# Two fold banks, additions first in layers 0 and 1, split register loads, and moved node steps in layer 2 of a four-layer graph network

## The chip, the cores and the metric

The kernel runs on one core of one Trainium2 chip. The metric is device microseconds of one execution. The kernel before took 5033.61 us (median of 3 runs, 5026.01 to 5036.93). One execution of it was also profiled: it took 5043.4 us, and its span in the trace, from the first to the last instruction, is 5041.5 us.

## The reference, cut to what matters

There are 6250 nodes with 256 features each and 106250 edges, sorted by their destination. Each of four layers gathers a row per edge, works on it, and sums the rows by destination node. Then it does dense work on the nodes and writes the table that the next layer gathers from.

```python
h = relu(layernorm(x)); x = x + L0(h)      # edges sorted by dst
h = relu(layernorm(x)); x = x + L1(h)
h = relu(layernorm(x)); x = x + L2(h)
h = relu(layernorm(x)); x = x + L3(h)

# L0: n = segment_sum(edge_weight[:, None] * h[src], dst)
#     out = leaky(h @ W1.T + b1 + (n + n * h) @ W2.T + b2); out / max(|out|, eps)
# L1: relu(h @ W1.T + segment_sum((h @ W2.T)[src], dst))
# L2: e = relu(raw @ W_e1.T + b_e1) @ W_e2.T + b_e2
#     edge = (e * (clip(polarity, 0, 1) + 0.01)) @ W_le.T + b_le
#     aggr = segment_sum(relu(h[src] + edge), dst)
#     g = (h + aggr) @ W_g1.T + b_g1
#     relu(layernorm(g) * ln_g + ln_b) @ W_g2.T + b_g2
# L3: r = silu(silu(silu(rbf @ M1) @ M2) @ M3); tpw = r @ M4
#     messages from tpw, (h @ W_up)[src] and edge_sh; segment_sum over dst
#     A = sums @ W_lin; B = polynomial in A; out = B @ WB + h @ Wsc, normalised over all nodes
```

## The kernel before, in words

**Tiles.** Edges lie in tiles of 128. An iteration takes 17 tiles, in six groups (`GROUPS`, sizes 3, 3, 3, 3, 3, 2, numbered 0 to 5). A layer has 49 iterations, and there are also 49 blocks of 128 nodes, so each iteration carries the dense work of about one block. The layers follow each other, and each engine runs its own program. They meet at semaphores.

**One group of edges.** GpSimd issues one indirect DMA per tile (L553), which gathers 128 rows into `rows`. It may refill a group only when TensorE has summed that group of the iteration before (`summed`). VectorE builds `hot`, a 0/1 matrix of edges against a window of 32 nodes (L1083; in layer 0 times the edge weight, L1090). TensorE multiplies it with the rows into `ps_sum` (`pe_sum`, L623; in layer 3 L627 and L632). ScalarE copies the result to `parts` (L1518). TensorE adds the three partial sums and turns them into `ps_fold` (`pe_fold`, L644). VectorE adds `ps_fold` to the accumulator `acc` (`ve_add`, L1109) at a column that it read into a register. TensorE folds a group only when the addition of the group before is done (semaphore `added`), since there is one `ps_fold`.

**The column registers.** `load_starts` (L1352, L1354) reads six window starts of the iteration from `base_i` into six registers of VectorE: four in the first load, two in the second. Both stand in group 0.

**Order in a group, layers 0 and 1.** VectorE: `hot` of two groups ahead, register loads (group 0 only), low half of the small network (`ve_r3_lo`, L1138, group 3), `ve_early_lo` (L1123, group 4), `node(2k)`, the addition of group k-2, `node(2k+1)`, copies of z out of PSUM (L1132, group 5). TensorE: a matmul of the small network (L669, groups 0 to 2), `node(2k)`, filler matmuls (`pe_keep_warm`, L904: four a group in layer 0, two in layer 1), sum k, fold k-1, `node(2k+1)`. In group 5 it computes the three z tiles of layer 2's `EARLY` groups, which are kept in DRAM.

**Node steps.** `node(p)` runs those steps of a block whose position is p, and for the block before those of position p + 12. The lists `PE_PARTS`, `ACT_PARTS` and that in `ve_parts` give the positions. So position 15 of VectorE means `node(3)` of the next iteration. In layer 2 the chain of a block is: `ve_sums_in` writes `q_t` (position 7, L1191) and clears `acc` (L1198); `pe_node_a` (8); `ve_first` (9); the layer norm (`ve_layer_norm`, 11); `pe_turn_y` (12); ScalarE's `act_y_t` (13, L1587); `pe_second` (14); `ve_second` (15); `ve_stats` (16, L1208, L1211); `act_root` (17); `ve_scale` (18); `act_h` (19, L1610); `pe_turn` (20); `act_h_t` (21); `pe_up` (22); `act_up` (23).

**Layer 2's edges.** For groups 0, 2, 3 and 5, TensorE computes a (`pe_a`, L680) and one z tile per edge tile (`pe_z`: L685 and six of L687 to L689). ScalarE turns a into a rounded and a full copy (L1522, L1523, four passes), VectorE takes their difference (`ve_r_lo`, L1117). `ve_msg` (L1154) adds z to the rows and ScalarE applies the relu (L1561). The order of TensorE in this layer is written out by hand in `pe_edges_2`.

**Layer 3's edges.** TensorE makes `tpw` (L733, L734), VectorE multiplies it with the rows (`ve_u`, L1170 to L1172) and keeps a ring of three groups.

Of the kernel before, what the change touches and what calls it, by code (L numbers as in the profile page):

```python
# [36 lines left out]
ADDED_LATE = ((-2,), (), (-1,), (1,), (), (3,))  # L37
# [31 lines left out]
def build(nc, io, n_nodes, n_edges):  # L69
# [7 lines left out]
    with ExitStack() as ctx:  # L77
# [115 lines left out]
        ps_acc = ps_fold[:, :, 0:WIN]  # L193
# [442 lines left out]
        def pe_fold(pe, it, k, w, nw):  # L636
# [5 lines left out]
            pe.wait_ge(added, g + NG * nw)  # L642
            for c in range(2):
                mm = pe.matmul(ps_acc[:, c, :], parts[0:n * WIN, k % 2, c * P:(c + 1) * P], stacked[0:n * WIN, :],  # L644
                               start=True, stop=True, skip_group_check=True)
# [143 lines left out]
        def pe_turn(pe, l, b):  # L789
# [11 lines left out]
        def pe_edges(pe, l, it, nw, node, first):  # L801
            i = it - layer_its[l][0]
            if nw > 1:
                for k in range(NG):
# [17 lines left out]
            for k in range(NG):  # L822
# [10 lines left out]
                if l == 3:  # L833
                    pe_fold_behind(pe, it, k, 2, first)
                node(2 * k)
                if l < 2:
# [3 lines left out]
                    pe_fold_behind(pe, it, k, 1, first)  # L840
# [66 lines left out]
        def pe_close(pe, l):  # L907
            last = layer_its[l][1] - 1
            if l >= 2:
                pe_fold(pe, last, NG - 2, 0, 1)  # L910
                pe_sum(pe, l, last, NG - 1, 0, 1)
            pe_fold(pe, last, NG - 1, 0, 1)

        def run_layer(eng, l, nw, edges, parts, close=None):
# [29 lines left out]
            else:  # L944
# [5 lines left out]
                for _, part in parts:  # L950
# [189 lines left out]
        def ve_msg(ve, i, it, k):  # L1140
# [878 lines left out]
```

## Time and profile before

| | |
|---|---|
| median of 3 runs | 5033.61 us |
| profiled execution | 5043.4 us |
| its span | 5041.5 us |
| TensorE busy, of the span | 4352.1 us, 86% |
| GpSimd busy | 3277.7 us, 65% |
| VectorE busy | 2823.7 us, 56% |
| ScalarE busy | 2159.2 us, 43% |
| mean granted TensorE clock | 0.89 |

The shares are means over four layers with different limits, so they are read layer by layer below. An iteration holds 17 gathers: a count of gathers in a stretch, divided by 17, gives the iterations in it.

### The profile page before, as it was taken

Reading aid. Unit: us, or ns where it says so; the run is one execution under the profiler, and the core shown is the slowest. Engines: PE = TensorE matmul, PEld = TensorE weight load, DVE = VectorE, ACT = ScalarE, POOL = GpSimd, SP = SyncE. Lnnn points to the kernel's source line nnn. Section 1 sums busy time; section 2 is a strip of 40 time slices with the busy share of each in tenths; the row PEclk is TensorE's granted clock in tenths of the full one; section 3 lists DMA queues with packets and bytes.
Section 4 is the critical chain, followed back from the end, with each engine's and each line's share of the span. In section 5 each row is a group of like instructions: output and inputs, shape, how many; then the busy total and the mean of one; then the engine's idle time right before and its main releaser. Section 6 shows DMA issues by size and latency. Waiting matters only on the chain.

```text
span 5041.5 us, 116615 instructions
## 1 busy us (share of the span) xinstructions
PE 4352.1 (86%) x29963; PEld 2830.1 (56%) x29963; DVE 2823.7 (56%) x7953; ACT 2159.2 (43%) x4605; POOL 3277.7 (65%) x3346
## 2 busy tenths in 40 slices
PE   2889899989799999998899999999978888888883
PEld 1444444444455555555566666666656666666662
DVE  5344444444333333333566666666657888888886
ACT  2455555555455555554555555555541111111110
POOL 0777766676577777776666666666637767667761
PEclk7889989999898999998899999999988888888886
DMA  5555555555466666665555555555535555555552
GB/s 192 152 156 160 155 154 156 153 161 155 137 189 191 185 190 188 189 188 168 161 150 148 153 154 151 150 151 154 152 107 154 153 151 149 147 153 152 149 149 77
DMA packets 498849, 791.98 MB, mean 157 GB/s; under 512 B 157173, under 2 KB 366454, under 8 KB 498678
## 3 DMA queue, kind: packets, MB, share of 16 engines
q0 software_dynamic: 159936, 436.95, 30.8%
q1 hardware_dynamic: 199094, 181.07, 12.2%
q10 hardware_dynamic: 139776, 173.47, 10.5%
q8 instruction: 18, 0.29, 0.0%
q14 instruction: 25, 0.20, 0.0%
HBM read 636.96 MB, written 154.14 MB: 157 GB/s over the span
## 4 chain that ended last, share of the span: by engine, by line
PE 58%; issue 12%; DVE 10%; POOL 8%; DMA 5%; DVEq 3%; ACT 3%; SPq 1%; ACTq 0%; POOLq 0%
POOL rows L553 8%; PE ps_fold L644 7%; PE ps_sum L623 7%; PE ps_edge L904 5%; PE ps_edge L669 4%; PE ps_node L569 4%; PE ps_edge L680 3%; PE ps_edge L688 3%; PE ps_edge L689 3%; PE ps_edge L685 3%; PE ps_edge L687 3%; PE ps_node L570 3%; DMA rows<-table,idx 3%; PE ps_sum L632 3%; PE ps_sum L627 2%
## 5 line engine op out<-in xcount | busy, mean ns | idle before, releaser
L553 POOL DMA_INDIRECT rows<-table,idx x3332 | 3275.3, 983 | 1579.5 <-issue 1045.9
L1518 ACT COPY parts<-ps_sum 96x256 f32<-96x256 f32 (+1 forms) x1176 | 429.0, 365 | 1647.7 <-PE ps_sum L632 987.6
L644 PEld LDWEIGHTS ps_fold<-stacked,parts 96*128 96x128 f32 (+1 forms) x4704 | 654.3, 200 | 572.7 <-issue 379.1
L644 PE MATMUL ps_fold<-stacked,parts 96*128 96x32 f32 (+1 forms) x4704 | 744.0, 282 | 232.2 <-DVE acc L1109 208.8
L1109 DVE TENSOR_TENSOR acc<-acc,ps_fold 128x64 f32 x1176 | 258.4, 220 | 741.3 <-PE ps_fold L644 641.6
L623 PE MATMUL ps_sum<-rows,hot 128*32 128x256 f32 x4998 | 585.7, 410 | 24.0 <-DMA rows<-table,idx 22.7
L669 PE MATMUL ps_edge<-arena,m_sums 128*128 128x384 f32 (+1 forms) x882 | 431.7, 603 | 52.7 <-DMA arena<-in_rbf 52.3
L904 PE MATMUL ps_edge<-zeros,ident 128*128 128x512 bf16 x1470 | 459.0, 427 | 0.0
L1154 DVE SCALAR_TENSOR_TENSOR rows<-ps_edge,ew,rows 128x256 f32<-128x256 f32 x539 | 260.8, 484 | 322.8 <-PE ps_edge L689 311.5
L1561 ACT ACTIVATE rows<-rows 128x768 f32<-128x768 f32 (+1 forms) x294 | 237.6, 808 | 376.5 <-DVE rows L1154 376.5
L623 PEld LDWEIGHTS ps_sum<-rows,hot 128*32 128x32 f32 x4998 | 135.6, 111 | 324.0 <-issue 274.0
L1083 DVE TENSOR_TENSOR hot<-iota,rel 128x96 f32<-128x96 f32 (+1 forms) x1176 | 292.1, 255 | 39.5 <-PE ps_sum L632 14.7
L733 PE MATMUL ps_edge<-m_hi,r_sb 128*128 128x256 f32 x833 | 268.3, 347 | 51.9 <-DVE arena L1172 47.2
L689 PE MATMUL ps_edge<-wc_hi,split 128*128 128x256 f32 x1078 | 303.4, 281 | 0.0
L688 PE MATMUL ps_edge<-wc_lo,split 128*128 128x256 f32 x1078 | 303.3, 281 | 0.0
L687 PE MATMUL ps_edge<-wc_hi,split 128*128 128x256 f32 x1078 | 303.0, 281 | 0.0
L632 PE MATMUL ps_sum<-arena 128*32 128x128 f32 x4998 | 288.7, 308 | 0.0
L685 PE MATMUL ps_edge<-bc,ones 128*128 128x256 f32 x833 | 284.4, 341 | 0.6 <-DVE split L1117 0.6
L1502 ACT ACTIVATE arena<-ps_edge 128x384 f32<-128x384 f32 x441 | 214.8, 491 | 161.1 <-PE ps_edge L669 159.4
L904 PEld LDWEIGHTS ps_edge<-zeros,ident 128*128 128x128 bf16 x1470 | 139.4, 106 | 248.4 <-issue 174.2
L632 PEld LDWEIGHTS ps_sum<-arena 128*32 128x32 f32 x4998 | 228.8, 124 | 72.7 <-issue 21.2
L1522 ACT ACTIVATE split<-ps_edge,be 128x384 fp32r<-128x384 f32 (+1 forms) x394 | 217.7, 552 | 117.2 <-PE ps_edge L680 115.9
(199 smaller groups left out, 7821.3 us busy)
## 6 DMA issues: line engine op xcount, KB each, us to landing
r<-arena ACTq DMA_DIRECT2D x294, 192.0 KB
r_sb<-r SPq DMA_DIRECT2D x294, 192.0 KB
rows<-table,idx POOLq DMA_INDIRECT x3332
zg<-zg_stage ACTq DMA_DIRECT2D x98, 384.0 KB
early_sb<-zg SPq DMA_DIRECT2D x98, 384.0 KB, 4.7
arena<-in_raw SPq DMA_DIRECT2D x296, 96.0 KB
h_t_in<-h_t ACTq DMA_DIRECT2D x196, 128.0 KB
early_sb<-in_raw SPq DMA_DIRECT2D x196, 96.0 KB
```

The costliest lines, as they stand in the source:

```text
L553: pool.indirect_dma_start(rows[:, t, :], None, table[l], bass.IndirectOffsetOnAxis(ap=idx[:, t:t + 1], axis=0)).then_inc(rows_in[k], 16)
L623: mm = pe.matmul(part(j), hot[:, t0 + j, :], rows[:, t0 + j, :], start=True, stop=True, skip_group_check=True)
L632: mm = pe.matmul(out, hot4[:, q, 1 + x, :], u_ring[:, q, 4 + x:8:3 - x, :], start=False, stop=(x == 2), skip_group_check=True)
L644: mm = pe.matmul(ps_acc[:, c, :], parts[0:n * WIN, k % 2, c * P:(c + 1) * P], stacked[0:n * WIN, :], start=True, stop=True, skip_group_che ...
L669: pe.matmul(ps_edge[:, m % 2, 0:MW], w[:, :], src, start=True, stop=True).then_inc(mlp_mm[stage], 1)
L685: pe.matmul(z, rounded(ones[:, :]), rounded(bc3[:, :]), start=True, stop=False)
L687: pe.matmul(z, rounded(hi[:, c, :]), rounded(wc_hi[:, c, :]), start=False, stop=False)
L688: pe.matmul(z, rounded(hi[:, c, :]), rounded(wc_lo[:, c, :]), start=False, stop=False)
L689: mm = pe.matmul(z, rounded(lo[:, c, :]), rounded(wc_hi[:, c, :]), start=False, stop=(c == 1))
L904: pe.matmul(ps_edge[:, 3, :], ident[:, 0:P // 2].bitcast(BF16), zeros[:, :, :].rearrange("p c n -> p (c n)").bitcast(BF16), start=True, st ...
L1083: ve.tensor_tensor(hot[:, t0:t0 + n, :], iota[:, :].unsqueeze(1).broadcast_to([P, n, WIN]), where.unsqueeze(2).broadcast_to([P, n, WIN]), ...
L1518: act.copy(parts[0:n * WIN, k % 2, :], ps_parts[0:n * WIN, :]).then_inc(parts_out, 1)
```

## The change

**Layers 0 and 1.** Folds of odd groups go to `ps_tp[:, 2:4]`, those of even groups stay in `ps_fold`. With two places, a fold waits for the addition two folds back instead of one (`added >= g - 1 + NG`). The transposes of `h_new` move to `ps_node[:, 1]`, so that `pe_node_a` now also waits until ScalarE has copied the turned block before (`t_ht`). VectorE does the addition of group k-2 first in group k.

**All layers.** The four first starts of the next iteration are loaded at the end of group 4, the last two at the end of group 1. The register is taken up at each addition (`start_of`).

**Layer 2.** TensorE's fold 0 stands between the second and third z tile of group 3, fold 1 right behind the third, before sum 2. VectorE does additions 0 and 1 around the third message of group 3, then the node steps, and only then the difference for group 5 and its `hot`. The node steps `pe_second`, `pe_turn` and `pe_up` move from positions 14, 20, 22 to 16, 22, 23; `ve_second`, `ve_stats`, `ve_scale` from 15, 16, 18 to 17, 18, 20; `act_root`, `act_h`, `act_h_t` from 17, 19, 21 to 19, 21, 22. Layer 3 keeps its order but for the register loads.

```diff
-ADDED_LATE = ((-2,), (), (-1,), (1,), (), (3,))
+ADDED_LATE = ((-2,), (), (-1,), (), (), (3,))
...
-        ps_acc = ps_fold[:, :, 0:WIN]
+        def fold_tile(l, k, nw):
+            return ps_tp[:, 2:4, 0:WIN] if l < 2 and nw == 1 and k % 2 else ps_fold[:, :, 0:WIN]
+        def turned(l):
+            return ps_tp[:, 0:2, :] if l >= 2 else ps_node[:, 1, :].rearrange("p (c n) -> p c n", c=2)
...
-            pe.wait_ge(added, g + NG * nw)
+            pe.wait_ge(added, g - 1 + NG if l < 2 and nw == 1 else g + NG * nw)
...
+            if l < 3:
+                pe.wait_ge(t_ht, n if l < 2 else 2 * NB + 1)
...
-            pe_z(pe, i, 3)
-            pe_fold(pe, it, 0, 0, 1)
+            pe_z(pe, i, 3, (0, 1))
+            pe_fold(pe, 2, it, 0, 0, 1)
+            pe_z(pe, i, 3, (2,))
+            pe_fold(pe, 2, it, 1, 0, 1)
             node(6)
             pe_sum(pe, 2, it, 2, 0, 1)
-            pe_fold(pe, it, 1, 0, 1)
             node(7)
...
-                    [(8, pe_node_a), (12, pe_turn_y), (14, pe_second), (20, pe_turn), (22, pe_up)],
+                    [(8, pe_node_a), (12, pe_turn_y), (16, pe_second), (22, pe_turn), (23, pe_up)],
...
-                    [(7, sums_in), (9, ve_first), (11, ve_layer_norm), (15, ve_second), (16, ve_stats), (18, ve_scale)],
+                    [(7, sums_in), (9, ve_first), (11, ve_layer_norm), (17, ve_second), (18, ve_stats), (20, ve_scale)],
...
+        def load_first_starts(ve, i):
+            ve.reg_load(ve_base_regs[0:4], base_i[0:1, bass.ds(i * BPAD, 4)])
+        def load_last_starts(ve, i):
+            ve.reg_load(ve_base_regs[4:NG], base_i[0:1, bass.ds(i * BPAD + 4, NG - 4)])
+        def start_of(ve, k):
+            return ve.snap(ve_base_regs[k], min_val=0, max_val=NCOL - WIN)
...
+                if k == 1:
+                    load_last_starts(ve, i)
+                if k == 4:
+                    load_first_starts(ve, i + 1)
+        def ve_group_early(ve, l, i, it, k, node, first):
+            if k >= LAG or not first:
+                ve_add(ve, l, it, k - LAG, 0, 1, start_of(ve, k))
+            if k + 2 < NG:
+                ve_hot(ve, l, it, k + 2, 0, 1)
+            for m in MLP_REST_AT[l][k]:
+                ve_r3_lo(ve, l, i, m)
+            if k == EARLY_LO:
+                ve_early_lo(ve, it)
+            node(2 * k)
+            node(2 * k + 1)
+            if k == EARLY_Z:
+                ve_early_out(ve, it)
+        def ve_group_2(ve, l, i, it, k, node, first):
+            if k == 3:
+                ve_msg(ve, i, it, 3, (0, 1))
+                ve_add(ve, l, it, 0, 0, 1, start_of(ve, 2))
+                ve_msg(ve, i, it, 3, (2,))
+                ve_add(ve, l, it, 1, 0, 1, start_of(ve, 3))
+                node(6)
+                node(7)
+                ve_r_lo(ve, i, 5)
+                ve_hot(ve, l, it, 5, 0, 1)
+                return
...
-                     [(4, act_load_ht), (10, act_g_root), (13, act_y_t), (17, act_root), (19, act_h), (21, act_h_t), (23, act_up)],
+                     [(4, act_load_ht), (10, act_g_root), (13, act_y_t), (19, act_root), (21, act_h), (22, act_h_t), (23, act_up)],
```

**Where it shows in the order: VectorE, group 0 of a layer 0 iteration.** Before, from the second register load to the first addition (ISA rows set registers or only wait):

```order
L1354 TENSOR_LOAD base_i
L1355 ISA
L1258 TENSOR_SCALAR small<-small 128x1
L1260 RECIPROCAL small<-small 128x1
L1262 ISA
L1262 SCALAR_TENSOR_TENSOR x_all<-y,small,x_all 128x256
L1208 BN_STATS small<-x_all 128x6
L1211 BN_AGGR small<-small 128x2
L1103 REGISTER_ALU
L1104 REGISTER_ALU
L1109 ISA
L1109 TENSOR_TENSOR acc<-acc,ps_fold 128x2x32
```

Now, from behind `hot` of group 1 on (L1095 and L1102 are `hot`, L1270 and L1272 begin the norm step that is L1258 and L1260 above):

```order
L1370 ISA
L1116 REGISTER_ALU
L1121 ISA
L1121 TENSOR_TENSOR acc<-acc,ps_fold 128x2x32
L1083 REGISTER_ALU
L1095 ISA
L1095 TENSOR_TENSOR hot<-iota,rel 128x96
L1102 REGISTER_ALU
L1102 TENSOR_TENSOR hot<-hot,ew 128x96
L1269 REGISTER_ALU
L1270 TENSOR_SCALAR small<-small 128x1
L1272 RECIPROCAL small<-small 128x1
```

The addition now stands ahead of `hot` of group 2 and of the block's norm step, and the loads are gone from here.

**TensorE, layer 2, behind the last z tile of group 3.** L644 is now L652, L623 is L631, L761 is L772, and L569 is L577. Before:

```order
L644 MATMUL ps_fold<-stacked,parts 128x32 x2
L611 REGISTER_ALU
L614 REGISTER_ALU
L616 REGISTER_ALU
L623 MATMUL ps_sum<-rows,hot 32x256 x3
L644 MATMUL ps_fold<-stacked,parts 128x32 x2
L761 MATMUL ps_tp<-ident,h_new 128x128 x2
L741 REGISTER_ALU
L569 MATMUL ps_node<-w_all,q_t 128x256
L570 MATMUL ps_node<-w_all,q_t 128x256
```

Now:

```order
L652 MATMUL ps_fold<-stacked,parts 128x32 x2
L619 REGISTER_ALU
L622 REGISTER_ALU
L631 MATMUL ps_sum<-rows,hot 32x256 x3
L749 REGISTER_ALU
L577 MATMUL ps_node<-w_all,q_t 128x256
L578 MATMUL ps_node<-w_all,q_t 128x256
```

The transpose of `h_new` has left this place, and one fold stands ahead of the sum; the other is between the z tiles.

**VectorE, layer 2, group 3.** L1117 is `ve_r_lo`, L1083 `hot`, L1217 and L1219 `ve_scale`, L1109 addition 1 and L1191 `q_t`. Before, from behind addition 0 on:

```order
L1116 ISA
L1117 TENSOR_TENSOR split<-arena,split 128x2x256
L1083 ISA
L1083 TENSOR_TENSOR hot<-iota,rel 128x64
L1217 RECIPROCAL small<-small 128x1
L1219 SCALAR_TENSOR_TENSOR small<-small 128x1
L1103 REGISTER_ALU
L1109 ISA
L1109 TENSOR_TENSOR acc<-acc,ps_fold 128x2x32
L1184 REGISTER_ALU
L1191 ISA
L1191 TENSOR_TENSOR q_t<-h_t_in,acc 128x256
```

Now, from addition 1 (L1121) on, which also stands behind the third message:

```order
L1370 ISA
L1121 ISA
L1121 TENSOR_TENSOR acc<-acc,ps_fold 128x2x32
L1220 BN_STATS small<-x_all 128x6
L1221 REGISTER_ALU
L1223 BN_AGGR small<-small 128x2
L1196 REGISTER_ALU
L1203 ISA
L1203 TENSOR_TENSOR q_t<-h_t_in,acc 128x256
L1210 COPY acc<-zeros 128x2x128
L1128 ISA
L1129 TENSOR_TENSOR split<-arena,split 128x2x256
```

The mean and variance steps (BN, L1220 and L1223) are now ahead of `q_t` (L1203). The difference for group 5 (L1129), which was ahead of it, is behind it.

## Rows read from the trace of the kernel before

**Rows 1.** Busy time by stretch: one inside each of layers 0 to 3; columns first.
```profile
core 0: us, PE busy (x) PEld busy (x) DVE busy (x) ACT busy (x) POOL busy (x), PEclk, DMA share, GB/s
300.00:1200.00 900.00, 802.88 (x4545) 438.77 (x4544) 385.81 (x1305) 487.36 (x918) 628.00 (x652) 0.92 0.53 155
1350.00:2200.00 850.00, 808.25 (x4461) 460.36 (x4460) 316.15 (x1009) 438.09 (x894) 647.69 (x665) 0.91 0.64 188
2600.00:3500.00 900.00, 832.39 (x5502) 581.54 (x5501) 576.44 (x1550) 522.54 (x1122) 566.76 (x560) 0.94 0.51 151
3800.00:4850.00 1050.00, 897.26 (x9122) 704.07 (x9125) 859.54 (x2229) 164.69 (x521) 740.00 (x754) 0.87 0.52 152
```

**Rows 2.** Costliest groups, GpSimd, 300 to 1200 us (layer 0).
```profile
L553 POOL DMA_INDIRECT rows<-table,idx x652 | 628.7, 964 | 272.1 <-issue 161.3 <-PE ps_sum L623 110.4 <-DMA idx<-in_src 0.3
```

**Rows 3.** Source view of the table store, once a block of layer 0.
```profile
L1613 ACTq DMA_DIRECT2D table<-h_new x49: 338/338/349, 185.0 to 1302.1; - x49
```

**Rows 4.** Waits of TensorE, layer 0: waited for, us, times, longest.
```profile
PE ps_fold L644 <- DVE acc L1109: 97.1, 39, 2.6
```

**Rows 5.** Timeline, layer 0: start us, us, engine, line, operation, idle before.
```profile
699.25 0.15 DVE L1258 TENSOR_SCALAR small<-small 128x1 f32<-128x1 f32 x1 [1.12 <-issue]
...
701.27 0.22 DVE L1109 TENSOR_TENSOR acc<-acc,ps_fold 128x64 f32 x1
...
701.55 0.63 PE L644 MATMUL ps_fold<-stacked,parts 64*128 64x32 f32 x4 [2.56 <-DVE acc L1109]
```

**Rows 6.** Source view of the two register loads: ns min/median/max.
```profile
L1352 DVEq TENSOR_LOAD <-base_i x200: 346/351/1032, 120.8 to 4949.1; - x100
...
L1354 DVEq TENSOR_LOAD <-base_i x196: 521/523/536, 121.9 to 4929.9; - x196
```

**Rows 7.** Waits of TensorE, layer 2 (2600 to 3500 us).
```profile
PE ps_tp L761 <- ACT h_new L1610: 37.3, 33, 1.1
PE ps_node L569 <- ACT y_t L1587: 30.3, 33, 0.9
```

**Rows 8.** Timeline of TensorE in one iteration of layer 2.
```profile
3011.64 0.70 PE L569 MATMUL ps_node<-w_all,y_t 128*128 128x256 f32 x2 [0.92 <-ACT y_t L1587]
...
3022.49 0.60 PE L644 MATMUL ps_fold<-stacked,parts 96*128 96x32 f32 x4
3024.22 0.69 PE L761 MATMUL ps_tp<-ident,h_new 128*128 128x128 f32 x2 [1.13 <-ACT h_new L1610]
3024.71 1.19 PE L569 MATMUL ps_node<-w_all,q_t 128*128 128x256 f32 x2
```

**Rows 9.** Busy time by stretch; columns as Rows 1, ninth is the granted clock.
```profile
3024.30:3027.60 3.30, 3.30 (x10) 1.89 (x10) 2.49 (x7) 1.10 (x2) 2.39 (x4) 0.50 0.29 87
...
4311.10:4317.80 6.70, 5.93 (x52) 4.19 (x43) 6.63 (x15) 0.37 (x1) 3.26 (x5) 0.50 0.35 99
```

**Rows 10.** Timeline of VectorE in the same iteration.
```profile
3018.63 0.42 DVE L1208 BATCH_NORM_STATS2 small<-x_all 128x6 f32 x1
3019.19 0.18 DVE L1211 BATCH_NORM_AGGREGATE small<-small 128x2 f32<-128x6 f32 x1
...
3024.04 0.42 DVE L1191 TENSOR_TENSOR q_t<-h_t_in,acc 128x256 f32<-128x256 f32 x1 [0.37 <-DVE acc L1109]
```

**Rows 11.** Timeline of ScalarE in the same iteration.
```profile
3028.25 0.58 ACT L1522 ACTIVATE split<-ps_edge,be 128x384 fp32r<-128x384 f32 x1 [0.94 <-PE ps_edge L680]
...
3030.12 0.37 ACT L1518 COPY parts<-ps_sum 96x256 f32<-96x256 f32 x1
```

**Rows 12.** Waits of TensorE, layer 3 (3800 to 4850 us).
```profile
PE ps_fold L644 <- DVE acc L1109: 81.0, 45, 2.0
PE ps_edge L733 <- DVE arena L1172: 35.5, 43, 1.1
```

**Rows 13.** Timeline, layer 3: the addition behind the register loads, the fold behind it.
```profile
4309.38 0.22 DVE L1109 TENSOR_TENSOR acc<-acc,ps_fold 128x64 f32 x1 [0.97 <-issue]
...
4309.74 0.60 PE L644 MATMUL ps_fold<-stacked,parts 64*128 64x32 f32 x4 [1.91 <-DVE acc L1109]
```

More of the change, by code:

```diff
@@ L833, in pe_edges @@
                 if l == 3:
-                    pe_fold_behind(pe, it, k, 2, first)
+                    pe_fold_behind(pe, l, it, k, 2, first)
                 node(2 * k)
@@ L839, in pe_edges @@
                     pe_sum(pe, l, it, k, 0, 1)
-                    pe_fold_behind(pe, it, k, 1, first)
+                    pe_fold_behind(pe, l, it, k, 1, first)
                 elif k:
@@ L1146, in ve_msg @@
                 ve.wait_ge(zg_in[EARLY.index(k)], i * 16 + 16)
-            for t in range(n):
+            for t in tiles or range(n):
                 if early:
@@ L1381, in ve_edges @@
                 ve_r_lo(ve, i, 0)
+            if first:
+                load_first_starts(ve, i)
             if l < 3:
@@ L1398, in ve_edges @@
-                for m in MLP_REST_AT[l][k]:
-                    ve_r3_lo(ve, l, i, m)
-                if l < 2 and k == EARLY_LO:
-                    ve_early_lo(ve, it)
-                if l == 3:
-                    if k == 0:
-                        ve_hot(ve, l, it, 0, 0, 1)
-                    ve_u(ve, i, it, k, 1)
-                node(2 * k)
-                if l == 3 and k + 1 < NG:
-                    ve_hot(ve, l, it, k + 1, 0, 1)
-                if k == 0 and l == 3:
-                    starts = load_starts(ve, i, NG)
@@ L1411, in ve_edges @@
-                if l == 2:
-                    for g in ADDED_LATE[k]:
-                        if g >= 0 or not first:
-                            ve_add(ve, l, it, g, 0, 1, starts[g + LAG])
-                elif k >= LAG or not first:
-                    ve_add(ve, l, it, k - LAG, 0, 1, starts[k])
-                node(2 * k + 1)
-                if l < 2 and k == EARLY_Z:
-                    ve_early_out(ve, it)
+                {0: ve_group_early, 1: ve_group_early, 2: ve_group_2, 3: ve_group_3}[l](ve, l, i, it, k, node, first)
@@ new lines, in ve_group_2 @@
+        def ve_group_2(ve, l, i, it, k, node, first):
[9 more added lines that the diff above has]
+                return
+            ve_msg(ve, i, it, k)
+            if k == 5:
+                ve_add(ve, l, it, 2, 0, 1, start_of(ve, 4))
+            if k in KEPT:
+                ve_r_lo(ve, *next_kept(i, k))
+            if k + 2 < NG:
+                ve_hot(ve, l, it, k + 2, 0, 1)
+            node(2 * k)
+            for g in ADDED_LATE[k]:
+                if g >= 0 or not first:
+                    ve_add(ve, l, it, g, 0, 1, start_of(ve, g + LAG))
+            node(2 * k + 1)
@@ L1421, in ve_close, with ve_group_3 @@
+        def ve_group_3(ve, l, i, it, k, node, first):
+            if k == 0:
+                ve_hot(ve, l, it, 0, 0, 1)
+            ve_u(ve, i, it, k, 1)
+            node(2 * k)
+            if k + 1 < NG:
+                ve_hot(ve, l, it, k + 1, 0, 1)
+            if k >= LAG or not first:
+                ve_add(ve, l, it, k - LAG, 0, 1, start_of(ve, k))
+            node(2 * k + 1)
         def ve_close(ve, l):
-            starts = load_starts(ve, NI, LAG)
             for k in range(LAG):
-                ve_add(ve, l, layer_its[l][1], k - LAG, 0, 1, starts[k])
+                ve_add(ve, l, layer_its[l][1], k - LAG, 0, 1, start_of(ve, k))
```

50 lines of the change are left out of this document (16 added, 34 removed).

## The prediction

> **What bounds the kernel now.** I read the busy time by stretches first, because the shares of the whole span are means over four layers. Dividing a stretch by its gathers and multiplying by 17 gives the length of an iteration: 900 / 652 x 17 = 23.47 us in layer 0, 850 / 665 x 17 = 21.73 in layer 1, 900 / 560 x 17 = 27.32 in layer 2, 1050 / 754 x 17 = 23.67 in layer 3 [rows 1]. Then I read who waits for whom in each layer.
>
> Layer 1 is bound by GpSimd. Its 665 gathers are busy 647.69 of 850 us, 0.974 each, which leaves 0.30 us between two [rows 1]. 17 x (0.974 + 0.30) = 21.7 us, which is what an iteration takes. Nothing that helps TensorE can pay there.
>
> Layer 0 has the same gathers (0.964 us each), but GpSimd also sits idle for TensorE's sums, 110.4 us in the stretch [rows 2]. TensorE in turn has one wait, for the addition: 97.1 us in 39 cases, 2.5 us per iteration [rows 4]. The timeline shows where. VectorE starts on the norm step at 699.25 after 1.12 us without work, does it, and only then adds (701.27); the fold at 701.55 had waited 2.56 us [rows 5]. Of these 1.12 us, 0.35 and 0.52 are the two register loads [rows 6].
>
> Layer 2 is bound by TensorE, 832.39 of 900 us busy [rows 1]. It has two waits per iteration, 37.3 us for `h_new` and 30.3 us for `y_t`, in 33 iterations [rows 7]: 1.13 and 0.92 us [rows 8]. Behind the first, the granted clock stands at 0.50 (1.2 GHz) for the 3.30 us from 3024.3 [rows 9]. The same mm2 that takes 0.70 us at 3011.64 takes 1.19 at 3024.71 [rows 8].
>
> Layer 3 is a loop of VectorE and TensorE. VectorE is idle 0.97 us before the addition behind the register loads, and the fold behind it has waited 1.91 us [rows 13]. That is 81.0 us in 45 cases, and 35.5 more for `ve_u` [rows 12]. Behind it the clock is at 0.50 for 6.7 us [rows 9].
>
> **Layer 0.** With two fold places, the fold of group 5 waits for the addition of group 3, which VectorE did a group earlier. The 2.5 us go. TensorE alone would then need 23.47 - 2.49 = 20.98 us, less than the 21.7 of the gathers, so GpSimd takes over and the gain is cut to 23.47 - 21.7 = 1.77 at the steady pace. Over the whole layer the pace was (1302.1 - 185.0) / 48 = 23.27 [rows 3], as GpSimd can run one iteration ahead at first. So (23.27 - 21.7) x 48 = 75 us. I add 5 us because TensorE ends the layer less far behind GpSimd: 80. Bounds: 40, if half of the wait comes back as a wait for `parts`, and 95 (gathers alone at 17 x 1.264 = 21.49, and 10 us less of tail). The new wait of `pe_node_a` for ScalarE's copy costs nothing here: the copy is at position 17, and `pe_node_a` of the next block is at 8 + 12 = 20, one and a half groups later.
>
> The filler matmuls stay, four per group. They are work TensorE now has room for, so I give them no price.
>
> **Layer 1.** No wait for an addition stood there, and GpSimd is the bound. 0, within 10 us either way.
>
> **Layer 2.** Taken one by one:
> - `pe_second` moves two blocks back, behind z tiles. `y_t` is ready by then. The 0.92 us go, and sum 5 is followed directly by group 3's a.
> - `pe_turn` moves from behind the wait at `node(8)` to `node(10)`. `h_new` is ready there. The 1.13 us go too.
> - But `pe_node_a` is now the first after sum 2, and needs `q_t`. That was no wait, since the fold of group 1 (3022.49) was followed by 1.13 us of pause and the transposes. Counting from the end T of the third z tile: fold 1 and sum 2 take TensorE to about T + 0.93. VectorE takes the third message (T + 0.2), addition 1 (T + 0.6), and then `ve_stats`, which moved in between: from its start to its second instruction 0.56 us, as from 3018.63 to 3019.19 [rows 10]. With some 0.3 of dispatch and 0.42 for `q_t`, it is ready at about T + 2.05. So a pause of 1.1 us stands where the one for `h_new` stood. Bounds: 0.3 (if statistics and `q_t` overlap more) and 2.0.
> - The half clock behind the pause probably stays, as the pause has the same length. It costs half of 3.30, 1.65 us [rows 9].
> - The difference for group 5 is now behind `q_t`, which pushes group 4's messages on VectorE back by about 1.1 us, ScalarE's relu of them as well, and with it the four passes over a and the copy of `parts` behind them, 1.87 us later (3028.25 to 3030.12) [rows 11]. If TensorE runs at full clock, it reaches sum 4 up to 1.3 us too early. If the half clock stays, it doesn't. So either 1.65 or 1.3 is paid, hardly both.
>
> The sum is 0.92 + 1.13 - 1.1 = 0.95 saved, x 48 = 46 us. Bounds: -20 (both prices paid, and the pause 0.5 longer), and 115 (the half clock gone, 2.4 us each).
>
> **Layer 3.** The two loads leave the path to the addition of group 0, so that it and the fold come 0.97 us earlier. They come back at the end of groups 1 and 4, 0.52 and 0.35 us [rows 6]. At group 4's end VectorE waits for a fold anyway. At group 1's end, `ve_u` of group 1, for which TensorE waits, is already done. I count 0 there, and the 0.52 us in full as the upper price. A shorter pause may also shorten the 6.7 us at half clock; half of 6.7 is 3.3 us. I think it likely to stay for the most part, and count 0.25 us of it. 0.97 + 0.25 = 1.22, x 48 = 58 us. Bounds: (0.97 - 0.52) x 48 = 22, and the gathers: 17 x (740.00 / 754 + 0.30) = 21.8 us, which gives (23.67 - 21.8) x 48 = 90.
>
> The Trainium skill (DMA: Bandwidth & Descriptors, Latency and other measured facts) puts a register load at some 600 ns at least. Here the loads took 351 and 523 ns [rows 6], so the trace decides. By the page, 1.2 us would leave the path in layer 3 and the term would be 11 us larger.
>
> **Sum.** 80 + 0 + 46 + 58 = 184 us. From the profiled 5043.4 that is 4859. The profiled execution is 9.8 us above the median of 5033.6, so the median should be about 4850.
>
> **Rivals.**
> - A, the above: 4850, own range 4795 to 4905. Chance 0.50.
> - B, layer 2 gives nothing and layer 3 only what the loads alone give. For it: the new pause at `pe_node_a` is as long as the old, a second may stand at sum 4, and the clock falls behind pauses. Against it: the wait for `y_t` is surely gone. 5034 - (80 + 0 + 30) = 4924. Chance 0.25.
> - C, both slow stretches of the clock go. For it: two pauses of layer 2 become one, and layer 3's is halved. Then layer 2 gains 115, layer 3 its bound of 90, layer 0 80: 5034 - 285 = 4749. Against it: a pause of 1.13 us was enough. Chance 0.12. The Trainium skill (TensorE: Matmul & The Clock Gate, HAM oscillation) says that repeated pauses between groups of matmuls throttle the engine each time, and the loss is half of the throttled time. By this rule, C needs the pauses gone, not only shortened; the trace agrees, with 0.50 behind 1.13 us [rows 8, 9].
> - D, the change doesn't do what it says in layer 0: the fold waits for ScalarE's `parts` or the sum instead, as ScalarE holds the copy behind its node steps. Half of layer 0's 80 is lost: 4885. Against it: rows 4 have no such wait. Chance 0.08.
> - E, slower. Additions first makes VectorE wait for a fold ahead of `hot`, `ve_r3_lo` and `ve_early_lo`. If `ve_early_lo` (in group 4, now behind the addition of group 2) ends later than TensorE's fold 3, the z tiles of group 5 wait, each iteration, in both layers. It decides from the point where VectorE is over 3 us behind TensorE. A loss of 2.5 us per iteration in layer 1 and of 2.5 + 1.77 against its floor in layer 0, less layers 2 and 3 as in B (30): 5034 + 120 + 35 - 30 = 5159. Against it: the addition waits for a fold that TensorE has done before it starts on group 4. Chance 0.05.
>
> **How the numbers follow.** What this kernel's runs can tell from no change is about 0.2%, 10 us. A, B, C and D are all faster, 0.95; E is slower. I leave 0.01 for no change and say 0.94, 0.01, 0.05. The range takes A whole, D, and most of B on one side and the near half of C on the other: 4765 to 4935.
>
> **What would show it.** Right: in layer 0 no wait of a fold for an addition, GpSimd's idle time for sums near zero and an iteration of 21.7 us; layer 1 unchanged; in layer 2 no waits for `y_t` or `h_new`, but one for `q_t` of about 1.1 us per iteration, and 26.4 us per iteration; in layer 3 the wait of the fold for the addition near 0.9 us and 22.5 us per iteration. Wrong: waits of TensorE for `parts` in layer 2 of over 1 us together with a clock below 0.94 would give B; a granted clock near 1.00 in layers 2 and 3 would give C; a wait of L685 for `early_split` would give E.

## The result

The changed kernel takes 4757.38 us, median of 4 runs (4750.47 to 4759.33), against 5035.27 us for 4 runs of the kernel before: a ratio of 0.9448, 95% interval 0.9431 to 0.9465. That is 278 us less. The prediction had 4850 us and a range from 4765 to 4935, so it had the side right and the size wrong: the time lies 93 us below the forecast, just under the range, and within 9 us of rival C's 4749.

The columns of the first block are those of [rows 1]; the stretches lie inside layers 0, 1, 2 and 3 of the changed kernel.

```profile
300.00:1150.00 850.00, 793.90 (x4616) 441.99 (x4611) 383.52 (x1318) 493.02 (x927) 649.52 (x659) 0.94 0.58 167
1300.00:2200.00 900.00, 870.16 (x4784) 493.80 (x4781) 328.17 (x1083) 468.36 (x960) 684.06 (x709) 0.91 0.64 190
2500.00:3400.00 900.00, 833.27 (x5981) 597.49 (x5980) 612.24 (x1683) 558.36 (x1216) 619.61 (x610) 1.00 0.56 165
3700.00:4600.00 900.00, 782.38 (x8619) 613.34 (x8612) 795.62 (x2109) 157.87 (x500) 681.02 (x704) 0.97 0.56 166
```

Read it as the prediction read [rows 1]: us of the stretch, divided by its gathers, times 17. An iteration is now 21.93, 21.58, 25.08 and 21.73 us in the four layers. The gathers alone need about 21.6 (0.97 each and 0.30 between two; in layer 0 they take 0.986, which makes it 21.9), so layers 0, 1 and 3 now stand at GpSimd's pace, and only layer 2 is bound by something else. The second thing to see is the column PEclk, the third from the end (not the ninth, as [rows 9] have it): the granted clock of TensorE is 1.00 in layer 2 and 0.97 in layer 3, where [rows 1] have 0.94 and 0.87.

Whole layers, from the first gather of a layer to the first of the next (layer 3 to the end of the program):

| us | before | after | gain | predicted |
|---|---|---|---|---|
| layer 0 | 1176 | 1099 | 77 | 80 |
| layer 1 | 1095 | 1085 | 10 | 0 (10 either way) |
| layer 2 | 1376 | 1275 | 101 | 46 |
| layer 3 | 1265 | 1169 | 97 | 58 |

So layers 0 and 1 went as forecast, and layers 2 and 3 gave 94 us more than forecast.

The waits of TensorE in layer 2, 2500 to 3400 us, 36 iterations (to be held against [rows 7]); columns: waited for, us, times, longest:

```profile
PE ps_node L577 <- DVE q_t L1203: 49.0, 36, 1.4
PE ps_sum L631 <- ACT parts L1557: 17.2, 35, 0.5
```

Both old waits are gone. The wait for `q_t` is there, 1.36 us each, and one for `parts` of 0.49 us. The same place in the timeline of TensorE:

```profile
3017.38 0.53 PE L652 MATMUL ps_fold<-stacked,parts 96*128 96x32 f32 x4
...
3018.65 0.53 PE L652 MATMUL ps_fold<-stacked,parts 96*128 96x32 f32 x4
3019.11 0.63 PE L631 MATMUL ps_sum<-rows,hot 128*32 128x256 f32 x6
3021.10 0.67 PE L577 MATMUL ps_node<-w_all,q_t 128*128 128x256 f32 x2 [1.35 <-DVE q_t L1203]
```

The same in the timeline of VectorE:

```profile
3019.49 0.42 DVE L1220 BATCH_NORM_STATS2 small<-x_all 128x6 f32 x1
3020.07 0.18 DVE L1223 BATCH_NORM_AGGREGATE small<-small 128x2 f32<-128x6 f32 x1 [0.15 <-DVE small L1220]
3020.43 0.42 DVE L1203 TENSOR_TENSOR q_t<-h_t_in,acc 128x256 f32<-128x256 f32 x1 [0.18 <-issue]
```

And the stretch behind the pause (columns as [rows 9]):

```profile
3021.10:3024.40 3.30, 3.30 (x21) 1.98 (x21) 3.12 (x10) 1.14 (x2) 2.46 (x3) 1.00 0.43 125
```

The pause is longer than the one for `h_new` was (1.13 us, [rows 8]), and yet the 3.30 us behind it run at 2.4 GHz. It is so in all of the layer: none of its 47 pauses of 1.35 to 1.39 us for `q_t` has the half clock behind it, while all 47 pauses of 1.13 us for `h_new` in the kernel before had. VectorE spends 0.94 us (3019.49 to 3020.43) on the two statistics instructions ahead of `q_t`, most of it inside the pause.

In layer 3 the fold of group 5 waits 0.92 us instead of 1.91 [rows 13]:

```profile
4105.68 0.60 PE L652 MATMUL ps_fold<-stacked,parts 64*128 64x32 f32 x4 [0.92 <-DVE acc L1121]
```

TensorE's waits from 3700 to 4600 us (41.4 iterations), against [rows 12]:

```profile
PE ps_edge L741 <- DVE arena L1184: 49.4, 68, 1.0
PE ps_fold L652 <- DVE acc L1121: 35.8, 41, 0.9
```

The fold's wait fell from 1.83 to 0.86 us per iteration; the wait for `ve_u` rose from 0.80 to 1.19.

**Busy and idle per iteration.** A row of a stretch also splits an iteration of TensorE into busy time (its first sum over the iterations) and the rest. Here busy time is where the clock shows, since the instructions hardly change.

| us per iteration | busy | idle | sum | clock |
|---|---|---|---|---|
| layer 2 before | 25.27 | 2.05 | 27.32 | 0.94 |
| layer 2 after | 23.22 | 1.86 | 25.08 | 1.00 |
| layer 3 before | 20.23 | 3.44 | 23.67 | 0.87 |
| layer 3 after | 18.89 | 2.84 | 21.73 | 0.97 |

In layer 2, TensorE waits nearly as long as before; nearly all of the gain is busy time. In layer 3 it is two thirds.

### The profile page after: what moved, and what is told of

It reads as the page before. It is cut to its first block, busy times and chain, and to the rows that moved or that the text cites. A ratio compares the mean times of both kernels' runs of the same rounds, so it can differ in the third digit from the quotient of the medians.

```text
span 4757.5 us, 116893 instructions
## 1 busy us (share of the span) xinstructions
PE 4166.3 (88%) x29963; PEld 2727.0 (57%) x29963; DVE 2767.3 (58%) x7953; ACT 2147.0 (45%) x4605; POOL 3280.4 (69%) x3346
## 4 chain that ended last, share of the span: by engine, by line
PE 41%; issue 17%; POOL 14%; DVE 12%; DMA 9%; ACT 3%; DVEq 2%; SPq 1%; ACTq 0%; POOLq 0%
POOL rows L561 14%; DMA rows<-table,idx 5%; PE ps_sum L631 5%; PE ps_fold L652 4%; PE ps_edge L677 3%; PE ps_edge L688 3%; PE ps_edge L916 3%; PE ps_edge L697 3%; PE ps_edge L696 3%; PE ps_edge L695 3%; PE ps_edge L693 2%; PE ps_node L577 2%; DVE arena L1184 2%; DVE arena L1183 2%; PE ps_node L578 2%
## 5 line engine op out<-in xcount | busy, mean ns | idle before, releaser
L631 PE MATMUL ps_sum<-rows,hot 128*32 128x256 f32 x4998 | 587.2, 411 | 77.6 <-DMA rows<-table,idx 52.6
L652 PEld LDWEIGHTS ps_fold<-stacked,parts 96*128 96x128 f32 x3528 | 474.4, 194 | 261.6 <-issue 214.5
L652 PE MATMUL ps_fold<-stacked,parts 96*128 96x32 f32 x3528 | 534.2, 275 | 68.5 <-DVE acc L1121 43.6
L677 PE MATMUL ps_edge<-arena,m_sums 128*128 128x384 f32 (+1 forms) x882 | 419.4, 587 | 78.0 <-DMA arena<-in_rbf 74.7
L1121 DVE TENSOR_TENSOR acc<-acc,ps_fold 128x64 f32 x882 | 191.9, 218 | 441.5 <-PE ps_fold L652 421.5
L916 PE MATMUL ps_edge<-zeros,ident 128*128 128x512 bf16 x1470 | 437.9, 410 | 0.0
L1121 DVE TENSOR_TENSOR acc<-acc,ps_tp 128x64 f32 x294 | 65.3, 222 | 584.3 <-PE ps_tp L652 551.5
L631 PEld LDWEIGHTS ps_sum<-rows,hot 128*32 128x32 f32 x4998 | 135.5, 110 | 380.4 <-issue 284.1
L1095 DVE TENSOR_TENSOR hot<-iota,rel 128x96 f32<-128x96 f32 (+1 forms) x1176 | 292.3, 252 | 44.7 <-PE ps_sum L640 9.9
L741 PE MATMUL ps_edge<-m_hi,r_sb 128*128 128x256 f32 x833 | 248.3, 326 | 70.4 <-DVE arena L1184 65.7
L640 PE MATMUL ps_sum<-arena 128*32 128x128 f32 x4998 | 250.7, 277 | 0.0
```

The source lines that it names most:

```text
L631: mm = pe.matmul(part(j), hot[:, t0 + j, :], rows[:, t0 + j, :], start=True, stop=True, skip_group_check=True)
L652: mm = pe.matmul(fold_tile(l, k, nw)[:, c, :], parts[0:n * WIN, k % 2, c * P:(c + 1) * P], stacked[0:n * WIN, :], start=True, stop=True, s ...
L677: pe.matmul(ps_edge[:, m % 2, 0:MW], w[:, :], src, start=True, stop=True).then_inc(mlp_mm[stage], 1)
L916: pe.matmul(ps_edge[:, 3, :], ident[:, 0:P // 2].bitcast(BF16), zeros[:, :, :].rearrange("p c n -> p (c n)").bitcast(BF16), start=True, st ...
L1095: ve.tensor_tensor(hot[:, t0:t0 + n, :], iota[:, :].unsqueeze(1).broadcast_to([P, n, WIN]), where.unsqueeze(2).broadcast_to([P, n, WIN]), ...
```

## The experiments

What was open: is it the clock that gave more than forecast; why does the half clock not follow a pause longer than the one it followed before; which part of the change made layer 0's gain; and what of layer 2 is still to be had. Each median stands against the runs of the kernel before on the same chip, with the ratio and its 95% interval.

**The parts alone.** Three kernels, each the kernel before with one part of the change: the fold places and early additions of layers 0 and 1 (`e1_l01`), the split register loads (`e2_regs`), the order of layer 2 (`e3_l2`).

```diff
-            pe.wait_ge(added, g + NG * nw)
+            pe.wait_ge(added, g - 1 + NG if l < 2 and nw == 1 else g + NG * nw)
```

That is the core of the first; of the second and of the third:

```diff
+                if k == 1:
+                    load_last_starts(ve, i)
+                if k == 4:
+                    load_first_starts(ve, i + 1)
```

```diff
-            pe_z(pe, i, 3)
+            pe_z(pe, i, 3, (0, 1))
...
-                    [(8, pe_node_a), (12, pe_turn_y), (14, pe_second), (20, pe_turn), (22, pe_up)],
+                    [(8, pe_node_a), (12, pe_turn_y), (16, pe_second), (22, pe_turn), (23, pe_up)],
```

> Kernel before with the part on layers 0 and 1 alone: two fold places, transposes in the node bank, additions first (the register loads stay together, ahead of group 0's addition); layers 2 and 3 as before. Theory: the parts act each in their own layer, so only layers 0 and 1 get shorter, by the 76 and 10 us that they lost in the full change: 5035 - 86 = 4949. Rival: part of that gain came from the split of the loads, since VectorE was idle 1.12 us at them in group 0; then layer 0 stays above 22.5 us per iteration and the run near 4985.

> Kernel before with the register loads split alone (four at the end of group 4, two at the end of group 1). Theory: layer 3's whole gain of 97 us is this, as nothing else changed there; layer 0 also gains about 0.9 us of its 2.5 us wait per iteration, some 40 us: 5035 - 137 = 4898, and the granted clock in layer 3 rises to about 0.97. Rival: layer 3 gained only because layer 2 left it a better state or phase of the clock; then layer 3 keeps 23.7 us per iteration less 0.5 to 1.0, and the run is near 4960.

> Kernel before with layer 2's part alone: node steps moved, folds 0 and 1 and additions 0 and 1 moved; register loads together in group 0. Theory: layer 2 alone gets shorter, by the 101 us of the full change, with the granted clock at 1.00 in the layer and a pause of 1.35 us for q_t: 4934. Rival: without the split loads VectorE is later at group 0 and the half clock comes back: 0.95 us per iteration only, 4989.

Measured, against 5038.92 us: `e1_l01` 4948.77 (0.9826, 0.9810 to 0.9843), `e2_regs` 4855.32 (0.9638, 0.9622 to 0.9655), `e3_l2` 4936.68 (0.9794, 0.9778 to 0.9810). The first and third are as expected. The second gave 184 us: layer 3 as in the whole change (1265 to 1171), and layer 0 in full as well (1176 to 1086), where 40 had been expected. The three gains add up to 376 us, the whole change gave 278: the first two both count layer 0 (88 us in `e1_l01`, 90 in `e2_regs`, 77 in the whole).

How `e2_regs` does it with one fold place, from 300 to 1100 us: first the stretch, then TensorE's waits, ahead of all that of the fold, which the prediction wanted gone.

```profile
300.00:1100.00 800.00, 743.65 (x4405) 416.63 (x4404) 370.63 (x1259) 473.55 (x888) 608.35 (x630) 0.96 0.58 169
```

```profile
PE ps_fold L644 <- DVE acc L1109: 24.2, 28, 1.3
PE ps_edge L669 <- DMA arena<-in_rbf: 19.0, 26, 1.3
PE ps_sum L623 <- DMA rows<-table,idx: 12.9, 25, 1.0
```

The wait of the fold is not gone: 0.65 us are left per iteration of the 2.5 of [rows 4]. TensorE waits for transfers instead, 0.86 us, so that its idle time fell by 1.0 (2.54 to 1.52), where 0.87 us of loads were taken out of VectorE's way. Its busy time fell by 0.86: 20.07 us per iteration at 0.96, where it was 20.93 at 0.92. Together that is 1.88, enough for the 1.77 us that let GpSimd take over. `e1_l01` is at 0.96 in this layer too; whether the clock would give its part alone was not tried in layer 0.

**Is the price the clock?** `e4_fill` keeps the order of layer 2 and its waits, and puts matmuls whose result nobody reads into the pause for `h_new`; `e7_fill3` does the same in layer 3 ahead of the fold of group 5, with the register loads where they were.

```diff
+FILL2 = 8
...
+            for _ in range(FILL2 if not first else 0):
+                pe.matmul(ps_tp[:, 2:4, :].rearrange("p c n -> p (c n)"), ident[:, 0:P // 2].bitcast(BF16),
+                          zeros[:, 0, :].bitcast(BF16), start=True, stop=True)
```

```diff
+FILL3 = 14
...
+                if l == 3 and k == 1 and not first:
+                    for _ in range(FILL3):
+                        pe.matmul(ps_tp[:, 0:2, :].rearrange("p c n -> p (c n)"), ident[:, 0:P // 2].bitcast(BF16),
+                                  zeros[:, 0, :].bitcast(BF16), start=True, stop=True)
```

> Kernel before, with eight filler matmuls of 256 columns put ahead of the transposes of h_new at node(8) in layer 2, where TensorE paused 1.13 us. Nothing else is moved; their product is never read. Theory: the half clock in layer 2 came from what stood there, a fold, a sum, a fold and the pause. With the pause filled the clock stays at 1.00 and an iteration loses the 1.65 us of the half clock: 27.32 to 25.7, 5035 - 78 = 4957. Rival: the clock falls for a reason that the fillers don't touch (the pause for y_t too, the small matmuls around); then 27.3 stays and the run is 5035 or a little above.

> Kernel before, with fourteen filler matmuls of 256 columns ahead of group 5's fold in layer 3, where TensorE paused 1.91 us behind the register loads. The loads stay where they were, and VectorE is as late as before. Their product is never read. Theory: of layer 3's 94 us, 0.97 us per iteration (46 us) are the loads on VectorE's path and the rest is the clock; the fillers give back the clock's part alone: 23.9 to about 22.8 us, 5037 - 50 = 4987. Rival: VectorE sets the pace, and TensorE's clock is hidden behind it: no gain, 5037.

`e4_fill`: 4976.42 us, 0.9876 (0.9859 to 0.9892) of 5038.92. `e7_fill3`: 4961.58 us, 0.9862 (0.9836 to 0.9888) of 5035.72. Both take 1 to 2% less than the kernel before, clear of the interval, though both only add work. The first gave 62 us where 78 had been expected, the second 74 where 50 had been. The timeline of `e4_fill` around the pause and its stretch from 2600 to 3500 us:

```profile
3015.61 0.60 PE L645 MATMUL ps_fold<-stacked,parts 96*128 96x32 f32 x4
3016.05 1.04 PE L888 MATMUL ps_tp<-zeros,ident 128*128 128x256 bf16 x8
3017.34 0.44 PE L762 MATMUL ps_tp<-ident,h_new 128*128 128x128 f32 x2 [0.26 <-ACT h_new L1614]
```

```profile
2600.00:3500.00 900.00, 856.54 (x6073) 607.28 (x6072) 607.95 (x1635) 547.06 (x1180) 620.41 (x592) 1.00 0.54 160
```

`h_new` comes no earlier (the fold ends at 3015.61 + 0.60 = 3016.21, and the transposes start 1.13 us behind it, as before), the wait of 0.92 us for `y_t` is still there, and the iteration still falls from 27.31 to 25.91 us: 1.4 us. Nothing else was changed, and the clock of the stretch is 1.00 with the pause filled, where [rows 1] have 0.94. TensorE is busy 856.54 / (592 / 17) = 24.60 us per iteration, 23.56 without the fillers, against 25.27: the half clock cost 1.7. For layer 3, the stretch from 3850 to 4850 us of `e7_fill3` and its waits:

```profile
3850.00:4850.00 1000.00, 898.42 (x9890) 713.78 (x9884) 873.82 (x2278) 168.22 (x532) 741.75 (x758) 0.97 0.55 159
```

```profile
PE ps_edge L734 <- DVE arena L1177: 50.4, 45, 1.1
```

22.43 us per iteration against 23.67, with the loads still in VectorE's way; the whole layer went from 1265 to 1197 us, so 69 of the 97 us that it gained come from the clock alone. The second row shows something else: with a faster TensorE the wait for `ve_u` grows to 50.4 / 44.6 = 1.13 us per iteration, as it does in the changed kernel, so it's TensorE's pace that lengthens this wait, and not the load that moved to the end of group 1.

**What keeps the clock up in layer 2?** The change does two things there. `e5_moves` moves only the node steps, `e6_folds` only the folds, additions and the third z tile (both out of `e3_l2`'s edit).

```diff
-                    [(8, pe_node_a), (12, pe_turn_y), (14, pe_second), (20, pe_turn), (22, pe_up)],
+                    [(8, pe_node_a), (12, pe_turn_y), (16, pe_second), (22, pe_turn), (23, pe_up)],
```

```diff
-            pe_z(pe, i, 3)
+            pe_z(pe, i, 3, (0, 1))
             pe_fold(pe, it, 0, 0, 1)
+            pe_z(pe, i, 3, (2,))
+            pe_fold(pe, it, 1, 0, 1)
```

> Kernel before with only the node steps of layer 2 moved to their new positions; folds and additions of layer 2 as before, register loads together. Theory: the waits for y_t and h_new go, and with them the half clock, as nothing of 1 us stands behind the fold, sum, fold any more; additions 0 and 1 still come late, so q_t is waited for. Layer 2 near 25.5 us per iteration, 1.8 x 48 = 86 us less: 4952. Rival: the pause for q_t then stands behind the fold, sum, fold just where the one for h_new did, the half clock stays, and only the 0.92 us for y_t are saved: 26.4 us per iteration, 4995.

> Kernel before with only the folds 0 and 1 and additions 0 and 1 of layer 2's group 3 moved; node steps at their old positions. Theory: the half clock came from fold, sum, fold and pause in a row, and parting the folds with a z tile is enough to keep the clock at 1.00, though both pauses stay: 27.3 to about 25.9 us, as with the fillers, 5037 - 66 = 4971. Rival: the pause for h_new has only grown by the time that the folds save, and the clock falls as before: 27.3, 5037.

`e5_moves`: 4999.96 us, 0.9933 (0.9908 to 0.9957): its rival held (4995), not its theory (4952). `e6_folds`: 4969.60 us, 0.9862 (0.9844 to 0.9880), where its theory said 4971. Here is `e5_moves`, its timeline and the clock behind the pause:

```profile
3016.83 0.53 PE L644 MATMUL ps_fold<-stacked,parts 96*128 96x32 f32 x4
3017.28 0.63 PE L623 MATMUL ps_sum<-rows,hot 128*32 128x256 f32 x6
3017.89 0.60 PE L644 MATMUL ps_fold<-stacked,parts 96*128 96x32 f32 x4
3020.50 0.93 PE L569 MATMUL ps_node<-w_all,q_t 128*128 128x256 f32 x2 [2.00 <-DVE q_t L1191]
```

```profile
3020.80:3024.10 3.30, 3.30 (x9) 1.48 (x8) 2.36 (x8) 1.38 (x3) 2.05 (x2) 0.50 0.38 99
```

And `e6_folds`, which has the new order of folds and the old pause, grown from 1.13 to 1.39 us:

```profile
3018.92 0.53 PE L644 MATMUL ps_fold<-stacked,parts 96*128 96x32 f32 x4
3019.38 0.63 PE L623 MATMUL ps_sum<-rows,hot 128*32 128x256 f32 x6
3021.40 0.44 PE L761 MATMUL ps_tp<-ident,h_new 128*128 128x128 f32 x2 [1.39 <-ACT h_new L1619]
```

The stretch behind that pause, and the one from 2600 to 3500 us:

```profile
3021.40:3024.70 3.30, 3.30 (x20) 2.19 (x23) 2.63 (x8) 1.10 (x2) 2.39 (x4) 1.00 0.35 102
...
2600.00:3500.00 900.00, 819.93 (x5812) 585.77 (x5811) 603.61 (x1633) 545.05 (x1184) 615.70 (x591) 0.99 0.54 160
```

The stretch of `e6_folds` has 0.99, not 1.00, so one iteration can't stand for all. Its next one has the same work and the same pause, and the half clock behind it:

```profile
3047.03 0.66 PE L761 MATMUL ps_tp<-ident,h_new 128*128 128x128 f32 x2 [1.39 <-ACT h_new L1619]
...
3047.10:3050.40 3.30, 3.30 (x10) 1.91 (x10) 2.47 (x7) 1.10 (x2) 1.27 (x3) 0.50 0.18 56
```

`e5_moves` has the opposite case one iteration before the one shown, 2.00 us behind fold, sum and fold, with the full clock behind them:

```profile
2995.09 0.67 PE L569 MATMUL ps_node<-w_all,q_t 128*128 128x256 f32 x2 [2.00 <-DVE q_t L1191]
...
2995.10:2998.40 3.30, 3.30 (x21) 1.97 (x21) 2.78 (x10) 1.88 (x4) 2.14 (x2) 1.00 0.29 86
```

Counted over all of layer 2 in the four traces, the place reads:

| | work ahead of the pause | pause, us | pauses with the half clock behind them |
|---|---|---|---|
| before | fold, sum, fold | 1.13 | 47 of 47 |
| `e5_moves` | fold, sum, fold | 2.00 | 38 of 47 |
| `e6_folds` | fold, z tile, fold, sum | 1.39 | 8 of 47 |
| after | fold, z tile, fold, sum | 1.35 | 0 of 47 |

So the length of the pause doesn't decide alone: pauses of 1.13 us all had the half clock behind them, and of the longer ones of 1.35 and 1.39 us few or none had. What stands ahead of the pause makes a large difference. In `e6_folds` and in the changed kernel the folds (32 columns each) no longer stand on both sides of the sum: a z tile parts them, and the sum is the last thing ahead of the pause. Which of the two counts was not taken apart. Nor is the work ahead the whole of it, since in `e5_moves` and `e6_folds` the same work and the same pause came out either way from one iteration to the next. What differs between those iterations, and why `e6_folds` has 8 such cases and the changed kernel none, stays open.

**What of layer 2 is left.** `e8_stats` is the changed kernel with the two statistics instructions a step earlier, away from in front of `q_t`.

```diff
-                    [(7, sums_in), (9, ve_first), (11, ve_layer_norm), (17, ve_second), (18, ve_stats), (20, ve_scale)],
+                    [(7, sums_in), (9, ve_first), (11, ve_layer_norm), (17, ve_second), (17, ve_stats), (20, ve_scale)],
```

> The changed kernel with ve_stats of layer 2 one place earlier (position 17, right behind ve_second, where VectorE waited 1.24 us for a z tile). Theory: q_t is ready 0.8 us earlier, the pause of 1.35 us for it falls to about 0.5, and layer 2 takes 24.3 us instead of 25.1: 4757 - 39 = 4718. Rival: with TensorE earlier, the wait for parts at sum 4 (0.50 us now) grows by as much, and nothing is gained: 4757.

4734.45 us, 0.9393 (0.9375 to 0.9412) of 5035.72. The wait for `q_t` fell from 1.36 to 0.88 us (2600 to 3400 us, 33 times):

```profile
PE ps_node L577 <- DVE q_t L1203: 28.9, 33, 0.9
```

and an iteration from 25.12 to 24.65, the same 0.47. A fall to 0.5 had been expected. VectorE had given 0.94 us to the two instructions; its timeline shows where half of that went:

```profile
3026.42 0.21 DVE L1121 TENSOR_TENSOR acc<-acc,ps_fold 128x64 f32 x1
3027.01 0.42 DVE L1203 TENSOR_TENSOR q_t<-h_t_in,acc 128x256 f32<-128x256 f32 x1 [0.37 <-DVE acc L1121]
```

`q_t` needs the result of addition 1 and now waits 0.37 us for it, which the statistics had covered. It starts 0.59 us behind the addition, where it was 1.07 (3019.36 to 3020.43).

**Are the two fold places needed?** `e9_nobanks` is the changed kernel with one fold place and the addition at its old place in layers 0 and 1; `e10_both` has that and the edit of `e8_stats`.

```diff
-            return ps_tp[:, 2:4, 0:WIN] if l < 2 and nw == 1 and k % 2 else ps_fold[:, :, 0:WIN]
+            return ps_tp[:, 2:4, 0:WIN] if False else ps_fold[:, :, 0:WIN]
...
-            pe.wait_ge(added, g - 1 + NG if l < 2 and nw == 1 else g + NG * nw)
+            pe.wait_ge(added, g + NG * nw)
```

> The changed kernel with layers 0 and 1 back to one fold place and to the addition between the node steps; the split loads and layer 2 stay. Theory: the split loads alone brought layer 0 to the pace of the gathers (e2), so this part adds nothing: layer 0 stays at 1086 to 1099 us and the run at 4745 to 4757. Rival: with everything in, layer 0 needs the second place; then the fold waits 1 us per iteration again, and it is slower by 20 us or more, 4777.

> e9 and e8 together: one fold place, split loads, layer 2's part, and ve_stats right behind ve_second. Theory: the two add up, as they act in different layers: e8's 22 us below the changed kernel and e9's 0 to 12, 4722 to 4735, and faster than the changed kernel. Rival: e9's part costs what it was there to save, and the result is slower than e8, over 4750.

`e9_nobanks`: 4747.20 us (4745.72 to 4749.34), 0.9421 (0.9404 to 0.9439) of 5037.73. `e10_both`: 4726.39 us, 0.9379 (0.9358 to 0.9400): the fastest here, 31 us under the changed kernel. Both are as expected: the fold places and early additions add nothing once the loads are split. The gathers of layer 0, 300 to 1050 us, of the changed kernel (columns: count, busy us, mean ns, idle ahead of them by what ended it):

```profile
L561 POOL DMA_INDIRECT rows<-table,idx x582 | 574.1, 986 | 177.3 <-issue 163.9 <-DMA idx<-in_src 7.3 <-PE ps_sum L631 6.1
```

And of `e9_nobanks`:

```profile
L561 POOL DMA_INDIRECT rows<-table,idx x593 | 570.6, 962 | 180.6 <-issue 170.6 <-PE ps_sum L631 7.6 <-DMA idx<-in_src 2.4
```

GpSimd's idle time for sums, 110.4 us in [rows 2], is gone in both. Layer 0 takes 1099 us with two places, early additions and split loads, 1088 without the split (`e1_l01`), 1086 with split loads alone, 1089 in `e9_nobanks`. These are single executions, and the old code of layer 0 took 1163 to 1191 us in those of `e3_l2` to `e7_fill3`; but the 10 us are in the medians too (4757.38 against 4747.20, with ranges that don't meet). In the changed kernel a gather of layer 0 takes 986 ns, where it takes 973, 967 and 962 in the three others; for 816 gathers that is 11 to 20 us, enough for the 10 that it is behind. Why its gathers take longer was not found. Which of `e1_l01`'s two halves, the second place or the early addition, brings layer 0 to its bound was not tried.

## Why the prediction was right and where it was wrong

**The bounds of the layers: right.** Layer 1 moved 10 us, the edge of what was allowed. Layer 0 ended at GpSimd's pace, 77 us for 80, with no fold waiting for an addition. What was not seen is that the gain did not need the fold places: the working took the 2.5 us wait as one thing that the second place removes, and never priced the 0.87 us of loads in layer 0, nor its clock. The 80 came out all the same, since either part alone brings the layer to the pace of the gathers.

**Layer 2, the waits: right in kind, but worth less than the sum said.** `y_t` and `h_new` gone, one for `q_t`: 1.36 us for 1.1, inside its 0.3 to 2.0. The wait of sum 4 for `parts` is 0.49 us for "up to 1.3", and the sum had it at nothing. So the waits gave 0.92 + 1.13 - 1.36 - 0.49 = 0.20 us per iteration, where the forecast rests on 0.95.

**The step that failed in layer 2** is "The half clock behind the pause probably stays, as the pause has the same length". The pause was longer and the clock stayed at 1.00, 0.94 to 1.00 over the stretch. By the busy times of `e4_fill` the clock was worth 23.56 against 25.27, 1.7 us per iteration, close to the 1.65 that the prediction had worked out from [rows 9]; it had the price right and put it on the wrong side. "So either 1.65 or 1.3 is paid, hardly both" failed with it: neither was, only 0.49. The whole is 27.32 - 25.08 = 2.24 us, where 0.95 was forecast. Of it, 1.7 is the clock and 0.19 the idle time. The remaining 0.35 is busy time that also went, and which part of the change took it is open: `e6_folds` stands at 23.59 and the changed kernel at 23.22, but some iterations of `e6_folds` still have the half clock, so the difference can't be put down to the moved node steps.

**The step that failed in layer 3** is "I think it likely to stay for the most part, and count 0.25 us of it". The busy time fell by 1.34 us per iteration. The term for the loads, 0.97, was right at the fold (1.83 to 0.86), and 0.39 of it came back as a longer wait for `ve_u`, so that idle time fell by 0.60. 1.34 + 0.60 = 1.94 where 1.22 was forecast. Layer 3 now runs at 21.73, the pace of the gathers, which the prediction had as its bound of 90 us; the whole layer gave 97.

So layer 2 gave 55 us more than its term and layer 3 39, together 94, where the forecast missed by 93. Rival C named this case and came within 9 us, with a chance of 0.12. Some of that is luck. Its 115 for layer 2 isn't what the working adds up to (0.95 + 1.65 = 2.60 us, 125), and one of its reasons, that two pauses become one, is not enough: `e5_moves` has the one pause and kept the half clock behind 38 of 47. Two more side figures are off by the working's own terms, the lower bound of layer 2 (0.95 - 1.3 - 0.5 = -0.85 us, -41 and not -20) and D (5034 - 40 - 46 - 58 = 4890, not 4885); neither enters the forecast. The argument used against C, "a pause of 1.13 us was enough", took one case of a pause for a rule about pauses, while in layer 2 of the kernel before the pause always stood behind the same fold, sum and fold.

The Trainium skill (TensorE: Matmul & The Clock Gate, HAM oscillation) puts the penalty at half of the throttled time; the runs agree (3.30 us at 0.50, 1.7 us lost). From the same section the prediction took, against C, that repeated pauses throttle the engine each time. The section's case has waits of some 3 to 5 us for a DMA between its groups of matmuls, longer than any pause here, so this was read wider than it stands there. For this loop as changed it does not hold: the pause of 1.35 us comes in every iteration of layer 2, the measured clock stays at 1.00, and the measurement decides.

## To carry to other kernels

When a stretch at half clock stands behind a pause, price two cases in full, kept and gone, and look at what the engine did ahead of the pause as well as at the pause: thin matmuls together and then a pause had the half clock behind them in 85 of 94 cases, the same work with a full tile between the folds in 8 of 94. Count over all iterations, as one of them can show either. A few unused matmuls in the pause are a cheap test of it, and here it was worth 1.4 us per iteration in layer 2 and 1.2 in layer 3. Where two edits both bring a layer to the same next bound, the second is worth nothing, and may be left out.

## Not expected of the hardware

- Only added work made the kernel faster: 8 matmuls in layer 2 gave 62 us, 14 in layer 3 gave 74.
- The clock was at 0.50 behind all pauses of 1.13 us, stayed at 1.00 behind all those of 1.35 us, and did either behind those of 1.39 and 2.00 us (table above).
- A register load's duration doesn't follow its size: 351 ns for four registers and 523 for two [rows 6].
